# A recommendation tower in fp32: eleven tables looked up by one-hot products instead of eight, and one small product per sample instead of one per four samples

### What does this kernel compute?

```
e = stack(tbl_f[ids[:, f]] for f in 26 tables)        # 512 x 26 x 128
combined = concat(e, dense)                           # 512 x 27 x 128
interact = einsum('bfd,bgd->bfg', combined, combined) # 512 x 27 x 27
z = the 351 entries of interact above the diagonal
h = relu(concat(z, dense) @ W1 + b1)                  # 479 -> 512
h = relu(h @ W2 + b2)                                 # 512 -> 256
y = h @ W3                                            # 256 -> 1
```

### What does the change do?

- `LOOKUP` has eleven tables, ten for all tiles and the eleventh (`FULL = 10`) for tiles 1 to 3. 61 gathers remain, in groups of four.
- The ids of a table are spread over the partitions by a DMA from DRAM into `ids_bc` (int16, in SBUF), ordered between the table loads; the PE products and the transposed ids go. The row numbers that DVE compares with lie in PSUM now. `split_lo` is two instructions of half the size.
- ACT's one-hot chunks of a table (2 or 3) are written by one instruction.
- The dense vectors come transposed from the host; ACT copies them into `featT`.
- Each sample has a product of its own, 26 columns loaded and 26 streamed, written to one of four column tiles of 32: 128 products per tile instead of 32.
- DVE transposes out of PSUM; the copies to `gram` are gone. Features are ordered so that the pairs are packed by 8 copies (three or four features each, to 381 columns, some of them twice or on the diagonal with weight zero).
- Layer 2 has `h1T` loaded and 256 columns of `W2` streamed, so its result has samples on the partitions; bias, relu and layer 3 are DVE's (`finish`). For the last tile the bias is a product on PE.
- PE's order is new: layers of tile t between the products of tiles t+1, dense parts of layer 1 where PE would wait for `z`. The warm-up is 12 products of 384 columns.

```diff
-LOOKUP = [1, 5, 8, 9, 10, 12, 13, 14]
+LOOKUP = [1, 5, 8, 9, 10, 12, 13, 14, 16, 19, 25]
-FULL = NL - 1
-LATER_T = 2
+FULL = 10
+LATER_T = 1
+ACHUNKS = [2, 3, 2, 2, 3] + [2] * (NL - 5)
+GROUPS = [[4, 4, 4, 4], [4, 4, 4, 3], [4, 4, 4, 3], [4, 4, 4, 2, 1]]
+GROUPS_AFTER = {2: [0], 3: [1], 4: [2], 5: [3], 7: [4], 8: [5], 9: [6]}
...
+            def gram(t, bank):
+                if bank == 0:
+                    pe.wait_ge(group_used, FIRST[t + 1])
+                    pe.wait_ge(table_used, FULL if t < LATER_T else NL)
...
+                for k in range(HALF):
+                    for s in range(SLOTS):
+                        p = s * S + bank * HALF + k
+                        last = nc.tensor.matmul(ps_gram[s * S:s * S + FI, bank, k * FI:(k + 1) * FI], featT[:, t, p // RUN, 0:FI, p % RUN],
+                                                featT[:, t, p // RUN, 1:F, p % RUN], start=True, stop=True, tile_position=(0, s * S))
...
+            for k in range(FULL):
+                lookup(k)
+                for n in GROUPS_AFTER.get(k, []):
+                    transpose_group(n)
+                if k == DENSE_AFTER:
+                    layer1_dense(0)
+            gram(0, 0)
+            lookup(FULL)
+            gram(0, 1)
+            transpose_group(FIRST[2] - 1)
+            layer1_dense(1)
+            transpose_group(FIRST[2])
+            transpose_z(0)
+            transpose_group(FIRST[2] + 1)
+            pairs(0)
+            gram(1, 0)
+            layer2(0)
+            gram(1, 1)
...
+            gram(t, 0)
+            layer2(t - 1)
+            gram(t, 1)
...
-                for a in range(ACHUNKS[k]):
...
-                    nc.scalar.activation(onehot[:, k % 2, VC - ACHUNKS[k] + a, at:B], away[:, away_at(k) + a, at:B], ACT.Relu,
-                                         scale=-1.0, bias=1.0).then_inc(onehot_act, 1)
+                nc.scalar.activation(onehot[:, k % 2, VC - ACHUNKS[k]:VC, at:B], away[:, k % 2, 0:ACHUNKS[k], at:B], ACT.Relu,
+                                     scale=-1.0, bias=1.0).then_inc(onehot_act, 1)
...
+                nc.vector.transpose(gramT[:, low:high, :],
+                                    ps_gram[:, :, 0:HALF * FI].rearrange("p b (q j) -> p j b q", j=FI)[:, low:high]
+                                    ).then_inc(gramT_done, 1)
...
+                for g in groups:
+                    last = nc.vector.tensor_copy(packed(t, g), square(g))
```

More of the change, by code:

```diff
@@ L63, in first_tile @@
+DENSE_AFTER = 6
 def first_tile(k):
     return 0 if k < FULL else LATER_T
[L70 to L88, removed]
@@ L91, in runs @@
[L91 to L98, removed]
+FI = F - 1
+GSIZE = [3, 3, 3, 3, 3, 3, 4, 4]
+GFROM = [sum(GSIZE[:_g]) for _g in range(len(GSIZE))]
+GPITCH = [_a + _m for _a, _m in zip(GFROM, GSIZE)]
+GAT = [sum(_m * _p for _m, _p in zip(GSIZE[:_g], GPITCH)) for _g in range(len(GSIZE) + 1)]
+ZC = 3
+ZK = GAT[-1] // ZC
+assert ZK * ZC == GAT[-1] and ZK <= P and sum(GSIZE) == FI
@@ L99, in runs, with pair_rows, build @@
+AHALF = 5
+JPART = [0, GFROM[2], GFROM[AHALF], FI]
+def pair_rows():
+    row = {(a, b): a * (2 * F - a - 1) // 2 + b - a - 1 for a in range(F) for b in range(a + 1, F)}
+    out = [None] * (ZC * P)
+    for g, size in enumerate(GSIZE):
+        for m in range(size):
+            j = GFROM[g] + m + 1
+            for i in range(j):
+                c, n = divmod(GAT[g] + m * GPITCH[g] + i, ZK)
+                out[c * P + n] = row[tuple(sorted((ORDER[i], ORDER[j])))]
     return out
-def build(nc, dense, ids, tables, W1, b1, W2, b2, W3, y):
+def build(nc, denseT_in, ids, ids_lookup, tables, W1, W2, b1, b2w3_in, y):
@@ L106, in build @@
     i32 = mybir.dt.int32
+    i16 = mybir.dt.int16
     ALU = mybir.AluOpType
@@ L226, in _ @@
[L226 to L235, removed]
@@ new lines, in _ @@
+            for c in range(ZC):
+                load_w1(c)
+            sp.dma_start(b1c[:, :], b1).then_inc(small_in, 16)
+            for c in range(C1 // 2):
+                load_w2(c)
+            sp.dma_start(b2w3[:, :, :].rearrange("p a n -> p (a n)"), b2w3_in.broadcast_to([P, 2 * N2])).then_inc(small_in, 16)
+            sp.wait_ge(y_ready, TILES)
+            with nc.allow_non_contiguous_dma(reason="four results of a sample row are 16 bytes"):
+                sp.dma_start(y.rearrange("(p t) o -> p (t o)", t=TILES), y_sb[:, :]).then_inc(y_out, 16)
@@ new lines, in transpose_last_z, with layer1_dense @@
+                nc.tensor.transpose(last_z[c][0:ZK], z[:, t % 2, c * ZK:(c + 1) * ZK], ident[:, :]).then_inc(ztp_last, 1)
+            def layer1_dense(t, columns=range(C1)):
+                if t == 0:
+                    pe.wait_ge(dense_in, 16)
+                    pe.wait_ge(w1_dense_in, 16)
+                elif 2 <= t < TILES - 1 or columns[-1] < C1 // 2:
+                    pe.wait_ge(h1_relu, C1 * (t - 1))
+                elif t == TILES - 1:
+                    pe.wait_ge(h1_relu, C1 * t)
+                for n in columns:
+                    nc.tensor.matmul(h1_of(t, n), w1[:, ZC, n * P:(n + 1) * P], denseT[:, t, :],
+                                     start=n == 0 or t == TILES - 1 and n == C1 // 2, stop=False)
@@ new lines, in layer1_pairs, with pairs @@
+            def layer1_pairs(t, c, columns=range(C1)):
+                for n in columns:
+                    last = nc.tensor.matmul(h1_of(t, n), w1[0:ZK, c, n * P:(n + 1) * P], zT[0:ZK, c, t % 2, :],
+                                            start=False, stop=c == ZC - 1 and n == columns[-1])
+                if c == ZC - 1:
+                    last.then_inc(h1_done, 1)
+            def pairs(t):
+                if t == 0:
+                    pe.wait_ge(w1_in, 16 * ZC)
+                pe.wait_ge(zT_done, t + 1)
+                for c in range(ZC):
+                    layer1_pairs(t, c)
@@ new lines, in layer2 @@
+            def layer2(t):
+                if t == 0:
+                    pe.wait_ge(w2_in, 16 * C1 // 2)
+                elif t < TILES - 1:
+                    pe.wait_ge(y_ready, t)
+                for c in range(C1):
+                    pe.wait_ge(h1_relu, C1 * t + c + 1)
+                    last = nc.tensor.matmul(ps_h2[t], h1T[:, t % 2, c, :], w2[:, c, :],
+                                            start=c == 0 and t < TILES - 1, stop=c == C1 - 1)
+                last.then_inc(h2_done, 1)
@@ new lines, in _ @@
+            gram(2, 0)
+            layer2(1)
+            gram(2, 1)
+            layer1_dense(TILES - 1, range(C1 // 2))
+            transpose_group(FIRST[3])
+            transpose_group(FIRST[3] + 1)
+            transpose_z(2)
+            pe.wait_ge(zT_done, TILES - 1)
+            for c in range(ZC):
+                layer1_pairs(2, c)
+                transpose_group(FIRST[3] + 2 + c)
+            t = TILES - 1
+            gram(t, 0)
+            layer2(t - 1)
+            gram(t, 1)
@@ L588, in _ @@
+            write_onehot(0)
             split_hi(0)
@@ L770, in _ @@
+            finish(2)
+            for low, high in zip(JPART, JPART[1:]):
+                transpose_gram(TILES - 1, low, high)
+            pack_pairs(TILES - 1, range(AHALF, AHALF + 2))
+            pack_pairs(TILES - 1, range(AHALF + 2, len(GSIZE)))
             copy_last_zT(1)
             copy_last_zT(2)
-            copy_y(TILES - 2)
-            copy_y(TILES - 1)
-_INS = ["r_dense_x", "ids"] + [f"tbl_{i}" for i in range(NTAB)] + ["W_top1", "b_top1", "W_top2", "b_top2", "W_top3"]
+            finish(TILES - 1)
@@ L779 @@
+_INS = ["denseT", "ids", "ids_lookup"] + [f"tbl_{i}" for i in range(NTAB)] + ["W1", "W2", "b1", "b2w3"]
 def kernel(**inputs):
```

701 lines of the change are left out of this document (259 added, 442 removed).

### Where does the old version spend its time?

One profiled execution on the slowest core, in us unless ns is written; L12 is line 12 of the kernel. 1 busy time (PEld: TensorE's weight loads), 2 busy tenths in 40 slices (PEclk: granted clock), 3 DMA queues, 4 the chain that ended last, 5 costly groups with the idle time before them and its releaser, 6 DMA issues. The chain is left out here.

```text
span 120.7 us, 2136 instructions
## 1 busy us (share of the span) xinstructions
PE 106.0 (88%) x722; PEld 92.9 (77%) x722; DVE 69.0 (57%) x198; ACT 79.2 (66%) x196; POOL 77.4 (64%) x88
## 2 busy tenths in 40 slices
PE   0999999999999999447988998399999996999992
PEld 0887867778678789437977897398999975999880
DVE  6099999988969633310499695015586010457402
ACT  4588899999999998743446356364766255446341
POOL 7777777776777777776777767777776770000200
PEclk9999999999999999996799999999999999999999
DMA  3994756364996212121211222112121211000000
GB/s 65 285 283 122 220 196 185 77 212 147 275 285 166 57 41 57 43 71 43 61 48 43 69 45 64 45 48 61 49 64 48 58 50 27 3 0 0 5 0 1
DMA packets 6009, 10.92 MB, mean 90 GB/s; under 512 B 2694, under 2 KB 3206, under 8 KB 5998
## 3 DMA queue, kind: packets, MB, share of 16 engines
q1 hardware_dynamic: 3630, 5.92, 17.4%
q0 software_dynamic: 2368, 4.85, 15.2%
HBM read 10.77 MB, written 0.00 MB: 89 GB/s over the span
## 5 line engine op out<-in xcount | busy, mean ns | idle before, releaser
L260 POOL DMA_INDIRECT rows<-in_tbl,ids_sb x74 | 74.1, 1002 | 22.4 <-issue 22.4
L689 DVE COPY gram<-ps_gram 32x104 f32<-32x104 f32 x64 | 17.1, 268 | 31.2 <-PE ps_gram L343 30.6
L343 PE MATMUL ps_gram<-featT 128*122 128x104 f32 x256 | 32.2, 280 | 1.1 <-DVE gram L689 1.1
L343 PEld LDWEIGHTS ps_gram<-featT 128*122 128x122 f32 x256 | 30.6, 195 | 1.9 <-issue 1.5
L671 DVE TENSOR_TENSOR onehot<-ps_h,vnr 125x1536 fp32r<-125x1536 f32 (+2 forms) x16 | 25.8, 1620 | 6.0 <-PE ps_h L288 2.9
L542 ACT COPY featT<-ps_tp 128x128 f32<-128x128 f32 (+3 forms) x40 | 21.6, 631 | 7.0 <-PE ps_tp L326 6.9
L555 ACT COPY gram<-ps_gram 32x104 f32<-32x104 f32 x64 | 15.3, 239 | 14.1 <-PE ps_gram L343 13.6
L312 PE MATMUL ps_gram<-onehot,table_hi 125*128 125x512 f32 x56 | 23.0, 411 | 0.0
L312 PE MATMUL ps_gram<-onehot,table_lo 125*128 125x512 f32 x56 | 22.0, 392 | 0.0
L326 PE MATMUL ps_tp<-ident,rows 128*128 128x128 f32 x74 | 12.3, 276 | 8.0 <-DMA rows<-in_tbl,ids_sb 7.2
L326 PEld LDWEIGHTS ps_tp<-ident,rows 128*128 128x128 f32 x74 | 8.9, 143 | 9.6 <-issue 7.1
(11 more groups left out here) (63 smaller groups left out, 98.8 us busy)
## 6 DMA issues: line engine op xcount, KB each, us to landing
table_raw<-in_tbl SPq DMA_DIRECT2D x8, 448.0 KB
rows<-in_tbl,ids_sb POOLq DMA_INDIRECT x74, 2.5
w1z<-in_W_top SPq DMA_DIRECT2D x1, 702.0 KB
w<-in_W_top SPq DMA_DIRECT2D x1, 512.0 KB, 9.4
table_raw<-in_tbl SPq DMA_DIRECT2D x8, 52.0 KB
dense_sb<-in_r_dense_x SPq DMA_DIRECT2D x1, 256.0 KB, 6.9
w1d<-in_W_top SPq DMA_DIRECT2D x1, 256.0 KB
ids_sb<-in_ids SPq DMA_DIRECT2D x1, 52.0 KB, 1.9
```

Of the source, the lines that this page charges most:

```text
L260: pool.indirect_dma_start(out=rows[:, t % ROWB, n, :], out_offset=None, in_=tables[f], in_offset=bass.IndirectOffsetOnAxis(ap=ids_sb[:, t, ...
L343: last = nc.tensor.matmul(ps_gram[n % 2][0:GM, k * GW:(k + 1) * GW], featT[:, t, q, :, :].rearrange("d s f -> d (s f)")[:, 1:1 + GM], feat ...
L689: last = nc.vector.tensor_copy(gram[rows_of, t % 2, :, g * QB:(g + 1) * QB], src)
```

### How long did it take before?

| what | value |
|---|---|
| time, median of three runs (121.8 to 122.86) | 121.88 us |
| profiled execution, first to last instruction (span) | 120.7 us |
| PE busy, matmul / weight load | 106.0 us (88%) / 92.9 us (77%) |
| ACT / DVE / POOL busy | 79.2 (66%) / 69.0 (57%) / 77.4 us (64%) |
| gathers on POOL | 74, 74.1 us busy |
| mean granted clock of PE | 0.984 of full |

### What was predicted before the run?

Before, ACT in the lookups, then POOL, then the tail; after, PE from 52.6 us on. Lookups 52.6 + other PE work 23.0 + waits 5.1 + products 18.4 + tail 9.6 = 108.7, + 1.2 outside the span = 109.9 us; range 100 to 127.

### Did it help?

Run time went down by 11.5%.

The changed kernel takes **108.23 us** (median of four runs, 107.65 to 109.34) against 122.21 us before in the same comparison: a ratio of 0.885, 95% interval 0.879 to 0.891. The forecast was 109.9 us.

What follows compares the result with a forecast made beforehand.

Steps and rivals of the forecast that it cites:

- Step 1: POOL's gathers: 61 instead of 74, the last starting at 83.9 us and landing at 86.4 us.
- Step 2: Table lookups: ACT sets the pace without a gap, ids land in about 2.5 us, products start at 52.6 us.
- Steps 3 and 4: PE from the lookups to the last product: other work 23.0 us, waits and changes of column tile 5.1 us.
- Step 5: Small products on PE: 18 ns per record, 4.6 us per tile, 18.4 us for four against 28 before.
- rival A: Products: column tiles work side by side at 8 ns, then gathers end last; 101.5 us, chance 0.19.
- Step 6: Tail behind the last product: 9.6 us against 11.1 before.
- Rival B: Products: nothing overlaps between column tiles, a record costs 26 ns, 6.7 us per tile; 118 us, chance 0.16.
- Rival C: Products: a price per record that columns don't change; 122.2 us at 30 ns, 153 at 60; chance 0.18.
- Rival D: Lookups: loads and spread ids late, each 0.5 us per table is 5 us; 115 us, no chance of its own.

Runs made afterwards that it cites:

- experiment 2: Changed kernel with the lookup ids stored in DRAM once per partition, so each partition reads a row of its own; 106.0 us, ratio 0.873.
- experiment 3: Changed kernel with ACT's one-hot chunks of a table written by one instruction each again; 108.89 us, ratio 0.893.
- experiment 5: experiment 2 with a third one-hot chunk of the eighth table moved from DVE to ACT; 105.5 us, ratio 0.866.
- experiment 1: Changed kernel with sixteen products of one column tile in a row before the next tile; 120.57 us, ratio 0.989.
- experiment 8: experiment 2 with ten tables and 64 gathers, the eleventh table gathered for all tiles; 107.34 us, ratio 0.873.
- experiment 9: experiment 5 with tile 0's products in quarters and the eleventh table's records between them in thirds; 105.74 us, ratio 0.867.
- experiment 7: Changed kernel without the products of every second sample, 512 records instead of 1,024; 101.15 us, ratio 0.831.
- experiment 10: experiment 9 with the first half of the products of tiles 1 and 2 put, in quarters, into PE's waits; 104.2 us, ratio 0.855.

### Why was the prediction right?

The time came out 1.7 us below the forecast, in the direction and for the main reason given: PE is the bound from the lookups on, the gathers are hidden and the small products are far cheaper. That it came so near is partly luck: inside the span errors of +1.95, +3.0 and -6.0 us nearly cancel. The 1.2 us outside the span, the median of the runs less the span of one of them, were too few as well: in each of the four runs the time is 1.8 us above that run's own span.

- *Step 1, gathers.* Right in what matters. The last starts at 84.84 us, forecast 83.9; POOL began 3.0 us late, behind the ids, and had fewer long gathers than feared. PE transposes the last group at 92.68 us and waits for no row.
- *Step 2, lookups.* The step that failed. It had ACT as the bound and the ids landing in 2.5 us, "like a gather". They took 5.31 us (4.5 to 4.7 in the five experiments that read them alike), and DVE, not ACT, then had no gap from 15.95 us to the end, after one wait of 1.1 us for PE. DVE's own sum (44.5 us) held; from 6.14 in place of 3.3 us it ends behind ACT's. ACT, which was to have no gap from 9 to 52 us, waited 1.3 us for PE. Its sum was too high, since the two copies per table take 0.52 us each, not 0.83 and 0.95; the distances, at 1.23 us for two chunks (31.43 to 32.66), were above both bounds. The products began at 54.55, forecast 52.6. Experiments 2, 3 and 5 settle it: the ids earlier, 2.2 us less; ACT dearer, the first product no later; DVE relieved, somewhat less.
- *Steps 3 and 4, other work and waits.* 43.5 - 12.4 = 31.1 us against 28.1. The changes of tile cost about what was taken (sixteen of 0.1 us or somewhat more). Not foreseen were the gap put down to "issue", 0.67 us here, and a wait of 0.36 us for the copy of the last group; the rest of the difference isn't assigned.
- *Step 5, the products.* The mechanism was right and the size off: 12.2 ns a record, not 18, and below the 13 to 23 of the forecast; 6.0 us less in all. The bound of 24 ns in proportion was met: experiment 1 has 25. Whether those 25 ns follow the columns or are a fixed price in one tile, no run tells. But 8 ns, rival A's pace, is what four tiles reach at their start, and pauses make 12 of it. What the Trainium skill's page "TensorEngine Tiling (Array Packing)" says under "Key Properties", that tiles load and multiply independently, agrees with 27, 14 and 8 ns in one, two and four tiles. The 60 cycles of "Instruction Overhead" (25 ns, the prediction's estimate) come near the pace within one tile; with tiles in turn they don't hold.
- *Step 6, the tail.* 9.45 us behind the last product, forecast 9.6.

The sum over: 52.6 + 1.95, 28.1 + 3.0 and 18.4 - 6.0 end the products at 98.05 in place of 99.1 us.

Rival A was near in its pace and wrong about what follows, as the gathers never came to bind. Rival B's price is that of experiment 1. Rival C, a price per record from 30 ns up, is excluded, but its concern was sound in another form: not each record, but a packet of 16,384 bytes of instructions can have a price once records are short (experiments 8 and 9). The Trainium skill's page "Runtime: NRT & Kernel Launch", under "Instruction fetch mechanics", gives such blocks (256 instructions) and holds their fetch to be mostly hidden by a floor of some 20 cycles per instruction. The block agrees with the packets here, of 16,384 bytes for about 127 records of two instructions; neither the floor (two instructions in 8 ns) nor the hiding (21 gaps) does. Rival D was right about late ids, which cost about 2 us once and not 0.5 per table.

Open stays what the short pauses of 0.2 to 0.3 us inside a stretch are. Experiments 1 and 7 show that they go where records are slower, and that some go where stretches are shorter. A late packet explains few of them: the one at 61.60 us of the changed kernel ends 1.5 us behind one, at a place of the gaps above, but the one at 55.40 us stands 25 us behind the last.

### What carries over to other kernels?

Small fp32 products belong in column tiles taken in turn, product by product: the same records cost 25 ns each in runs of one tile and 8 to 12 in turn over four. Long stretches of such records outrun their own instructions: the kernel with 256 of them in a row has gaps of 5.1 us in all (experiment 8). Longer work between them won nothing here by itself (experiment 9); placed in PE's waits for other engines they won 1.5 us (experiment 10). And look at how the first operand gets in: one DRAM row read by 128 partitions at the start held up the kernel by about 2 us, and a copy of it per partition took that back.

### What did the runs show of the hardware that was not expected?

- At the start of the kernel one DRAM row read for 128 partitions lands after 4.5 to 4.7 us in five profiles (5.3 in the changed kernel's), 128 rows of the same bytes after 2.5 to 2.6 in five others; another DMA issued beside it is late with it (4.0 to 4.2 us, 5.1 in the changed kernel's, against 2.3 to 2.4).
- PE's gaps "issue" of 0.3 to 1.6 us in and between stretches of short records, 21 in nine kernels, each ending 1.25 to 1.6 us behind a packet of the instruction queue.
- ACT's copy of 128 x 512 from PSUM into `featT` takes 667 ns with pairs of samples side by side in the destination, against 1.05 us for the layout before; no run changes the layout alone.
